# Latent attention with LoRA experts on eight cores: softmax sums by a matmul with ones, wide reciprocals, one buffer of guard squares, six exponential buffers

**Profile.** The page is one execution under the profiler, slowest core; times in us unless marked ns, Lnnn a source line. Parts: engine busy times, 40 slices in busy tenths (PEclk is TensorE's granted clock), DMA queues, the critical chain, the costliest instruction groups (busy, mean ns, idle before and its releaser), DMA issues.

```text
span 2651.2 us, 39576 instructions; the slowest of 8 cores (2630.3 to 2651.2 us)
## 1 busy us (share of the span) xinstructions
PE 2482.2 (94%) x13775; PEld 1173.0 (44%) x14010; DVE 1250.8 (47%) x1995; ACT 1045.0 (39%) x1192; POOL 161.6 (6%) x310
## 2 busy tenths in 40 slices
PE   1899998999999999999999998999999999999995
PEld 1555565344444444444444443444444444444442
DVE  3564124567666666666666667111551164113114
ACT  3555111666666666666666666000030023002103
POOL 0000000000000000000000000000000000000000
PEclk8888999999999999999999999999999999999998
DMA  9741713856545655565456551454674486347746
GB/s 216 183 184 64 132 37 50 107 81 90 77 72 78 90 73 74 78 90 81 72 74 90 79 72 64 158 167 153 212 238 153 143 256 220 112 143 231 231 141 207
DMA packets 62031, 336.25 MB, mean 127 GB/s; under 512 B 7432, under 2 KB 11792, under 8 KB 30736
## 3 DMA queue, kind: packets, MB, share of 16 engines
q0 software_dynamic: 43840, 248.67, 45.1%
q1 hardware_dynamic: 18000, 85.02, 10.0%
HBM read 422.93 MB, written 92.27 MB: 194 GB/s over the span
## 4 chain that ended last, share of the span: by engine, by line
PE 82%; ACT 7%; issue 4%; DVE 3%; DMA 3%; ACTq 0%; DVEq 0%; SPq 0%
PE psum L1179 32%; PE psum L839 8%; PE psum L784 7%; PE psum L434 6%; PE psum L857 6%; PE psum L844 5%; PE psum L806 4%; ACT pool L943 4%; PE psum L414 4%; PE psum L797 3%; DMA pool<-xb 2%; DVE pool L1000 2%; PE psum L386 1%; DMA pool<-x_kept 1%; PE psum L1198 1%
## 5 line engine op out<-in xcount | busy, mean ns | idle before, releaser
L1179 PE MATMUL psum<-pool 128*128 128x512 bf16 x4011 | 884.5, 379 | 4.5
L943 ACT ACTIVATE pool<-psum,pool 128x1024 bf16<-128x1024 f32 x512 | 562.0, 1115 | 389.7 <-PE psum L844 306.6
L1179 PEld LDWEIGHTS psum<-pool 128*128 128x128 bf16 x4096 | 398.4, 98 | 479.8 <-issue 4.5
L1000 DVE TENSOR_TENSOR pool<-pool 128x1024 f32<-128x1024 f32 (+2 forms) x480 | 586.6, 1222 | 30.9 <-ACT pool L943 9.8
L839 PE MATMUL psum<-pool 128*128 128x512 bf16 x1022 | 270.1, 379 | 49.1 <-ACT pool L943 48.3
L784 PE MATMUL psum<-pool 128*128 128x512 bf16 x1121 | 286.6, 379 | 5.1 <-ACT pool L896 0.7
L1364 DVE CAST pool<-psum 128x512 bf16<-128x512 f32 x62 | 41.1, 688 | 523.9 <-PE psum L1179 269.5
L1287 ACT CAST pool<-psum 128x512 bf16<-128x512 f32 x66 | 36.9, 585 | 617.6 <-PE psum L1179 321.5
L857 PE MATMUL psum<-pool 128*128 128x512 bf16 x931 | 246.2, 380 | 4.3 <-ACT pool L943 0.7
L434 PE MATMUL psum<-pool 128*128 128x384 bf16 x1024 | 174.6, 333 | 0.5 <-ACT pool L494 0.5
L784 PEld LDWEIGHTS psum<-pool 128*128 128x128 bf16 x1152 | 112.4, 98 | 138.0 <-issue 3.1
(11 more groups left out here) (171 smaller groups left out, 1672.1 us busy)
## 6 DMA issues: line engine op xcount, KB each, us to landing
pool<-wo_bf POOLq DMA_DIRECT2D x64, 1024.0 KB, 5.2
pool<-wbt_bf POOLq DMA_DIRECT2D x64, 1024.0 KB, 5.5
pool<-xb SPq DMA_DIRECT2D x32, 1024.0 KB, 7.1
wo_bf<-wo POOLq DMA_DIRECT2D x32, 1024.0 KB, 15.6
wbt_bf<-wbt POOLq DMA_DIRECT2D x32, 1024.0 KB, 15.4
pool<-wqb POOLq DMA_DIRECT2D x48, 384.0 KB, 10.4
pool<-xb SPq DMA_DIRECT2D x32, 512.0 KB, 9.6
out<-pool SPq DMA_DIRECT2D x32, 512.0 KB, 6.8
```

Of the source, the lines that this page charges most:

```text
L943: s.activation(out=PT_buf[i % 4][:], in_=bank(2 * (i % 2), 2), func=AF.Exp, bias=negB2[h % 2][:], scale=CSCALE).then_inc(s_exp)
L1000: v.tensor_tensor(out=acc_b[:] if kt == KT - 1 else acc_f[:], in0=PT_buf[(i - 1) % 4][:] if kt == 1 else acc_f[:], in1=PT_buf[i % 4][:], o ...
L1179: m = t.matmul(pbank(n, ti), out_all[:, k, ti * 128:(ti + 1) * 128], w_buf[q][:, k2, :], start=(k == 0), stop=(stage == "o" and k == NH - 1))
```

**Starting point.**

- median of 3 runs: 2661.77 us
- lowest, highest: 2656.27, 2663.25 us
- profiled execution, its own time: 2652.84 us
- its span (slowest core): 2651.2 us
- spans of the eight cores: 2630.3 to 2651.2 us
- PE busy: 2482.2 us (94%)
- DVE busy: 1250.8 us (47%)
- ACT busy: 1045.0 us (39%)
- chain that ended last: PE 82%, ACT 7%, issue 4%, DVE 3%, DMA 3%

**Computes.**

```
x = x + layernorm(attention(layernorm(x)))
x = x + layernorm(ffn(layernorm(x)))

attention, b = 4, s = 2048, 32 heads, ND = VD = 128, RD = 64:
    q  = rmsnorm(h @ w_qa) @ w_qb                 # per head 128 plain + 64 rotated
    kv = h @ w_kva; k_c = rmsnorm(kv[:512])       # per head k_nope, v = k_c @ w_kvb
    scores  = (q_nope . k_nope + rope(q) . rope(k)) * 192 ** -0.5
    attn    = softmax(scores)
    return (attn @ v) @ w_o

ffn: x @ W_base.T + b_base + top-2-of-8 LoRA experts of rank 16
```

**Patch.**

- The sum over partitions is one matmul per 512 queries, whose weights are the column of ones broadcast to 128x128, so that every partition receives the sum. There are two such units per head; the broadcast units by transposes are gone.
- VectorE takes the reciprocal of the 128x512 sums from PSUM into an SBUF buffer, and then multiplies with that buffer. The bank counts as read after the reciprocal; a new semaphore counts the multiplications.
- The guard's squares lie in two buffers, keys and queries side by side, and their sum takes two matmuls where it took four.
- ScalarE takes the squares of the next head after exponential 8 of a head, not after the last key unit.
- There are six buffers for exponentials where there were four.

```diff
--- before.py
+++ after.py
@@ -161,7 +161,6 @@
     magic = cc.take(128, [8], F32)
     gqa_b = cc.take(128, [QRK], F32)
     gkva_b = cc.take(128, [KVK], F32)
-    sq_krs = cc.take(RD, [S // 8], BF16)
     rotm_b = cc.take(128, [128], BF16)
     eps_ln = cc.take(128, [1], F32)
     ZLOW = (cc.off + 255) // 256 * 256
@@ -213,17 +212,17 @@
     q_rT = [vb.take(128, [2 * 512], BF16) for _ in range(2)]
     k_nT = [vb.take(128, [S], BF16) for _ in range(2)]
     v_sb = [vb.take(128, [KT * 2 * VD], BF16) for _ in range(2)]
-    PT_buf = [vb.take(128, [Q], BF16) for _ in range(4)]
+    NPT = 6
+    PT_buf = [vb.take(128, [Q], BF16) for _ in range(NPT)]
     acc_f = vb.take(128, [Q], F32)
     acc_b = vb.take(128, [Q], BF16)
     raw_f = vb.take(128, [Q], F32)
     qr_b = vb.take(128, [2, 512], BF16)
     ropet1 = vb.take(128, [512], BF16)
     ropet2 = vb.take(128, [512], BF16)
-    sq_s = vb.take(128, [S // 8], BF16)
-    sq_q = vb.take(128, [Q // 8], BF16)
-    sq_qrs = vb.take(RD, [Q // 8], BF16)
-    rsum_c = vb.take(128, [Q // 128], F32)
+    sq_n = vb.take(128, [S // 8 + Q // 8], BF16)
+    sq_r = vb.take(RD, [S // 8 + Q // 8], BF16)
+    rsum = [vb.take(128, [512], F32) for _ in range(2)]
     negB2 = [vb.take(128, [1], F32) for _ in range(2)]
     negB2b = vb.take(1, [2], BF16)
 
@@ -657,8 +656,8 @@
 
 
 
-    PIECES = {"q": QRK, "r": 1, "k": KVK, "v": 2 * KVK, "sum": 1, "bc": 1, "gsq": 1, "gb": 1}
-    PRESENT = {"q": NP, "r": NP, "v": NP, "k": NH, "gsq": NH, "gb": NH, "sum": NH, "bc": NH}
+    PIECES = {"q": QRK, "r": 1, "k": KVK, "v": 2 * KVK, "sum": 1, "gsq": 1, "gb": 1}
+    PRESENT = {"q": NP, "r": NP, "v": NP, "k": NH, "gsq": NH, "gb": NH, "sum": NH}
 
     def slots_of(h):
 
@@ -669,7 +668,7 @@
             [("q", p1, 1, 1), ("q", p1, 2, 0), ("q", p1, 2, 1)]
         kv = [("k", n, c) for c in range(4)] + [("v", p1, c if first else 4 + c) for c in range(4)]
         part = [(0, 0, 6), (0, 6, 12), (1, 0, 4), (1, 4, 8), (1, 8, 12), (2, 0, 4), (2, 4, 8), (2, 8, 12)]
-        small = [None, ("sum", h - 1), ("bc", h - 1, 0), ("bc", h - 1, 1), ("r", p1, 0) if first else None,
+        small = [None, ("sum", h - 1, 0), ("sum", h - 1, 1), None, ("r", p1, 0) if first else None,
                  ("gsq", n), ("r", p1, 1) if first else None, ("gb", n)]
         out = []
         for g in range(8):
@@ -680,13 +679,13 @@
     before_heads = [*[("k", 0, c) for c in range(4)], *[("v", 0, i) for i in range(8)],
                     ("q", 0, 0, 0), ("q", 0, 0, 1), ("r", 0, 0), ("q", 0, 1, 0), ("r", 0, 1), ("q", 0, 1, 1),
                     ("q", 0, 2, 0), ("gsq", 0), ("q", 0, 2, 1), ("gb", 0)]
-    after_heads = [("sum", NH - 1), ("bc", NH - 1, 0), ("bc", NH - 1, 1)]
+    after_heads = [("sum", NH - 1, 0), ("sum", NH - 1, 1)]
     slots = [slots_of(h) for h in range(NH)]
     ended = [[[u for u, _, to in slots[h][s] if to == PIECES[u[0]]] for s in range(KT)] for h in range(NH)]
     unit_order = before_heads + [u for h in range(NH) for s in range(KT) for u in ended[h][s]] + after_heads
     unit_no = {u: n for n, u in enumerate(unit_order)}
     unit_bank = {u: 6 + n % 2 for n, u in enumerate(before_heads)}
-    unit_bank.update({u: 6 if u[0] == "q" else 7 for u in unit_order[len(before_heads):-3]})
+    unit_bank.update({u: 6 if u[0] == "q" else 7 for u in unit_order[len(before_heads):-2]})
     unit_bank.update({u: 7 - n % 2 for n, u in enumerate(after_heads)})
     bank_before, seen = {}, {}
     for u in unit_order:
@@ -709,6 +708,7 @@
     s_acc = sem("exp_summed")
     s_pv = sem("pv_tile")
     s_raw = sem("pv_sbuf")
+    s_scaled = sem("pv_scaled")
     s_cast = [sem(f"bf16_block{i}") for i in range(2 * NOB)]
 
     unit_read = {}
@@ -806,23 +806,15 @@
                 m = t.matmul(out[:, e * 256:(e + 1) * 256], k_cT[:, k, kt * 128:(kt + 1) * 128],
                              wvb_buf[p % 2][:, k, :], start=(k == 0), stop=(k == KVK - 1))
         elif kind == "sum":
-            t.wait_ge(s_acc, acc_upto(16 * u[1] + 15))
-            for qb in range(8):
-                m = t.matmul(out[:, qb:qb + 1], acc_b[:, qb * 128:(qb + 1) * 128], ones_col[:],
-                             start=True, stop=True)
-        elif kind == "bc":
             _, h, c = u
-            t.wait_ge(*unit_read[("sum", h)])
-            for qb in range(4):
-                m = t.transpose(out[:, qb * 128:(qb + 1) * 128],
-                                rsum_c[:, 4 * c + qb:4 * c + qb + 1].to_broadcast([128, 128]), ident_f[:])
+            t.wait_ge(s_acc, acc_upto(16 * h + 15))
+            m = t.matmul(out, ones_col[:].to_broadcast([128, 128]), acc_b[:, c * 512:(c + 1) * 512],
+                         start=True, stop=True)
         elif kind == "gsq":
             t.wait_ge(s_sq, u[1] + 1)
             t.wait_ge(s_krsq, 1)
-            t.matmul(out[0:1, 0:256], ones_col[:], sq_s[:], start=True, stop=False)
-            t.matmul(out[0:1, 0:256], ones_col[0:RD, :], sq_krs[:], start=False, stop=True)
-            t.matmul(out[0:1, 256:384], ones_col[:], sq_q[:], start=True, stop=False)
-            m = t.matmul(out[0:1, 256:384], ones_col[0:RD, :], sq_qrs[:], start=False, stop=True)
+            t.matmul(out[0:1, 0:384], ones_col[:], sq_n[:], start=True, stop=False)
+            m = t.matmul(out[0:1, 0:384], ones_col[0:RD, :], sq_r[:], start=False, stop=True)
         else:
             t.wait_ge(s_negb, u[1] + 1)
             m = t.matmul(out[:, 0:1], ones_row[:], negB2b[:, 0:1], start=True, stop=True)
@@ -855,7 +847,7 @@
         t.wait_ge(s_exp, i + 1)
         for c in range(2):
             m = t.matmul(bank(4 + c), v_sb[p % 2][:, kt * 256 + j * 128:kt * 256 + (j + 1) * 128],
-                         PT_buf[i % 4][:, c * 512:(c + 1) * 512], start=(kt == 0), stop=(kt == KT - 1))
+                         PT_buf[i % NPT][:, c * 512:(c + 1) * 512], start=(kt == 0), stop=(kt == KT - 1))
         m.then_inc(s_pv)
 
     def att_pe(t):
@@ -899,8 +891,6 @@
         else:
             _, h, c = u
             s.copy(out=k_nT[h % 2][:, c * 512:(c + 1) * 512], in_=src).then_inc(s_ua)
-            if c == 3 and h >= 1:
-                act_squares(s, h)
 
     def act_squares(s, h):
 
@@ -910,10 +900,10 @@
         s.wait_ge(s_rope, 2 * p + 2)
         if h >= 1:
             s.wait_ge(s_unit, unit_no[("gsq", h - 1)] + 1)
-        s.activation(out=sq_s[:], in_=k_nT[h % 2][:, 0:S:8], func=AF.Square)
-        s.activation(out=sq_q[:], in_=q_nT[p % 2][j][:, 0:Q:8], func=AF.Square)
+        s.activation(out=sq_n[:, 0:S // 8], in_=k_nT[h % 2][:, 0:S:8], func=AF.Square)
+        s.activation(out=sq_n[:, S // 8:S // 8 + Q // 8], in_=q_nT[p % 2][j][:, 0:Q:8], func=AF.Square)
         for cq in range(2):
-            m = s.activation(out=sq_qrs[:, cq * 64:(cq + 1) * 64],
+            m = s.activation(out=sq_r[:, S // 8 + cq * 64:S // 8 + (cq + 1) * 64],
                              in_=q_rT[p % 2][RD * cq:RD * (cq + 1), j * 512:(j + 1) * 512:8],
                              func=AF.Square)
         m.then_inc(s_sq)
@@ -921,12 +911,12 @@
     def act_raw(s, h):
         s.wait_ge(s_pv, KT * (h + 1))
         if h >= 1:
-            s.wait_ge(*unit_read[("bc", h - 1, 1)])
+            s.wait_ge(s_scaled, 2 * h)
         s.copy(out=raw_f[:], in_=bank(4, 2)).then_inc(s_raw)
 
     def att_act(s):
         s.wait_ge(s_kcTev, KT)
-        s.activation(out=sq_krs[:], in_=k_ropeT[0:RD, 0:S:8], func=AF.Square).then_inc(s_krsq)
+        s.activation(out=sq_r[:, 0:S // 8], in_=k_ropeT[0:RD, 0:S:8], func=AF.Square).then_inc(s_krsq)
         for u in before_heads:
             if u[0] in ("q", "k"):
                 act_unit(s, u)
@@ -937,16 +927,18 @@
             for kt in range(KT):
                 i = KT * h + kt
                 s.wait_ge(s_smm, i + 1)
-                if i >= 4:
-                    s.wait_ge(s_pv, i - 3)
-                    s.wait_ge(s_acc, acc_upto(i - 4))
-                s.activation(out=PT_buf[i % 4][:], in_=bank(2 * (i % 2), 2), func=AF.Exp,
+                if i >= NPT:
+                    s.wait_ge(s_pv, i - NPT + 1)
+                    s.wait_ge(s_acc, acc_upto(i - NPT))
+                s.activation(out=PT_buf[i % NPT][:], in_=bank(2 * (i % 2), 2), func=AF.Exp,
                              bias=negB2[h % 2][:], scale=CSCALE).then_inc(s_exp)
                 for u in ended[h][kt]:
                     if u[0] in ("q", "k"):
                         act_unit(s, u)
                 if kt == 1 and h >= 1:
                     act_raw(s, h - 1)
+                if kt == 8 and h + 1 < NH:
+                    act_squares(s, h + 1)
         act_raw(s, NH - 1)
 
     def dve_unit(v, u):
@@ -973,12 +965,12 @@
                 v.wait_ge(s_pv, 2 * KT * (p - 1))
             v.tensor_copy(out=v_sb[p % 2][:, i * 512:(i + 1) * 512], in_=src).then_inc(s_uv)
         elif u[0] == "sum":
-            v.reciprocal(out=rsum_c[:], in_=src[:, 0:8]).then_inc(s_uv)
-        elif u[0] == "bc":
             _, h, c = u
```

(16 more changed lines are left out.)

**Forecast.** The prediction took TensorE to set the time in the attention heads. Bank waits of 145 to 175 us less 54 us of gains gave a net 90 to 120 us on 2662 us: 2762 us, range 2680 to 2815.

**Effect.** Slower: a run takes 4.0% more time than it did.

The changed kernel took 2765.79 us, median of 5 runs (2752.58 to 2791.09), beside 2661.77 us before: a ratio of 1.0399, 95% interval 1.0358 to 1.0440. It is slower by 4%. Executions in which the cores of one die show a lower clock and a longer span than those of the other are left out of every ratio in this document.

The account below looks back on a forecast made before the run.

Parts of the forecast that it names:

- this bank wait: Key units on TensorE: wait for bank 7 while VectorE's wide reciprocal reads it, 4.5 to 5.5 us per head.
- a straight line: VectorE's wide reciprocal: 7.5 ns a column from two narrow ones, giving 4.0 us for 512 columns, upper end of the estimate.
- The strongest rival: VectorE's reciprocal: increments are start-up cost, wide one some 0.7 us, no bank wait, about 2608 us; chance of faster 0.2.
- repeat count of 8: VectorE's reciprocal: the skill's iterated divide, said to fit the two narrow durations, though no row showed a wide one.
- TensorE's two waits a head: TensorE behind the two wide reciprocals: some 2.1 us at the first sum, 2.4 us or more at the second.
- The step that the second would be longer: Second sum of a head: TensorE waits 2.4 us or more, as VectorE has running sums to catch up with.
- The gains: TensorE in the attention heads: less matmul work and less idle time, 1.7 us x 32 = 54 us.
- 0.85 us a head of matmuls: TensorE per head: transposed broadcasts gone, two sum matmuls for eight tiny ones, two guard matmuls fewer, about 0.85 us.
- 0.85 us of waits ahead of the scores: TensorE's idle per head: moved squares and six exponential buffers take about 0.85 us off 1.4 us.

**Why the prediction was right.**

**Main cause.** The kernel became slower because VectorE's reciprocal of 128x512 takes 3.36 us and reads PSUM bank 7 all that time, while TensorE needs that bank for the next key unit 1.8 us after the sum matmul starts. TensorE stood idle 2.31 us at each of 60 such places, 138.4 us in all, and the whole kernel is 104 us slower. With the reciprocal replaced by a copy, and nothing else changed, the kernel took 0.983 of the time before instead of 1.040. Below, "the heads" is the time from the first to the last copy of a raw head output, 31 heads: 1150 us before, 1260 us after on average of the eight cores.

**The forecast of a slower kernel by this bank wait was right in mechanism and size.** It said 100 us slower, and 104 were measured. It put the reciprocal at 3.3 to 4 us, by a straight line through 178 ns for 4 columns and 208 ns for 8. The pace between 4 and 512 columns came out at (3358 - 178) / 508 = 6.3 ns a column, not 7.5, against 690 ns for a whole cast of 512. The strongest rival, that the increments are start-up cost and the wide one runs in some 0.7 us, was wrong. With a copy in the reciprocal's place, which has that pace, the time did come out at the rival's 2608 us within 9 us (0.983 of 2662 is 2617).

The Trainium skill (VectorE: DVE Perf Modes, First, the fixed hardware budget) says that the reciprocal iterates its divide with a repeat count of 8. The trace fits that, with 6.3 ns a column beside 1.3 for a cast. By the clock of 0.96 GHz that the same page gives under Specifications, 6.3 ns are an estimated 6 cycles a column, so the count of 8 is not the pace that was measured.

**TensorE's two waits a head were put at 2.1 us and at 2.4 us or more, 145 to 175 us in all.** Both measured 2.31 us, and all of them 138 us, which is below that range. The step that the second would be longer, because VectorE has running sums to catch up with, was wrong. TensorE was itself held up by the first wait, and VectorE's two running sums ended at 1014.20 (1011.65 and 2.55), just as the second reciprocal could start. It began 0.48 us after its sum matmul, and the first after 0.49 (14.19 less 13.71, 7.51 less 7.02).

**The gains were put at 54 us and measured 45.** The forecast was 0.85 us a head of matmuls and 0.85 us of waits ahead of the scores. With the copy in place of the reciprocal the heads took 1105 us against 1150. With the old sums kept, the other three parts gave 27 us of that, and the matmul with ones 18. The term that was too large is the wait: it fell from 44.6 to 27.5 us, 0.6 us a head. More than half of what remains stands behind the exponential that follows the squares, which in their new place still hold it up. The timeline of the kernel after:

```profile
1023.83 0.65 ACT L906 ACTIVATE pool<-pool 64x64 bf16<-64x64 bf16 x2
...
1024.50 1.11 ACT L933 ACTIVATE pool<-psum,pool 128x1024 bf16<-128x1024 f32 x1
...
1025.76 0.59 PE L831 MATMUL psum<-pool 128*128 128x512 bf16 x2 [0.67 <-ACT pool L933]
```

and of the kernel before, with the squares in their old place:

```profile
1016.91 0.59 PE L839 MATMUL psum<-pool 128*128 128x512 bf16 x2 [1.13 <-ACT pool L943]
```

The wait went from 1.13 us in nearly every head to 0.67 us in one and 0.45 in the next, and did not vanish: by an estimate 31 heads at 0.56 us are 17 of the 27.5 us that are left.

**A cost was missed, and it made up for terms that were too large.** On the core with the longest span the heads took 1265 us. The 1105 us of the run with the copy and the 138 us of waits for the reciprocal make 1243. The other 22 us are put down to matmuls at the lower clock. The timeline of the kernel after, and the granted clock of the same stretch (third column from the right):

```profile
1460.80 0.61 PE L836 MATMUL psum<-pool 64*128 64x512 bf16 x4
1463.72 1.86 PE L797 MATMUL psum<-pool 128*128 128x512 bf16 x4 [2.31 <-DVE pool L969]
1465.38 1.79 PE L849 MATMUL psum<-pool 128*128 128x512 bf16 x4
1467.01 1.03 PE L784 MATMUL psum<-pool 128*128 128x512 bf16 x4
```

```profile
1460.00:1465.00 5.00, 2.69 (x13) 0.78 (x11) 4.71 (x3) 1.64 (x2) 0.00 (x0) 0.85 0.00 0
1465.00:1470.00 5.00, 4.66 (x19) 1.59 (x17) 3.34 (x3) 1.95 (x3) 0.00 (x0) 0.81 0.00 0
```

The matmuls after this wait took 1.86 and 1.79 us where 1.03 is usual: they ran at 1.2 GHz, not 2.4. From start to start these two groups took 3.29 us where two at full clock take 1.72 (1012.84 less 1011.12), so 1.6 us were lost here, and 22 us would be some 14 such places out of 60; after most waits the matmuls ran at full clock. Over the heads the clock was 0.98 on this core and 0.99 on one where the heads took 1255 us, and 1.00 in the kernel before. The 22 us are a remainder, but the clock gives about as much: (1 - 0.98) x 1265 is 25.

So the sum on this core is 138 us of waits plus 22 us of clock less 45 us of gains, 115 us; the profiled spans differ by 113. The forecast had put the waits at 160 us less 54 of gains, and nothing for the clock. That its net came within 4 us is luck in part: the clock that it left out is about the size of what it had too much in the waits.

**What the forecast did not see is that the bank was only the first place where it shows.** When ScalarE copied the sums out of PSUM, so that bank 7 came free in 0.59 us, the kernel still took 1.030 of the time before. VectorE works in the order of its queue, and two reciprocals with their multiplications are 8.1 us of it within 11 us. The value units' casts, which also free bank 7, came late: TensorE waited up to 3.6 us for one and 66 us for all, and the clock over the heads fell to 0.96 on the core that took longest. With the second reciprocal moved behind the running sums of the next head, where the queue had been idle for 6 us, the same work left the kernel faster than before: 2609 us beside 2637. In the heads, the run with ScalarE's copies took 1221 us, the same with the move 1124, the one with no reciprocal 1105.

**The other three parts were worth more beside the wide reciprocals than without them.** With four buffers, the old guard and the squares in their old place the wide reciprocals cost 7.5%, not 4%, and the heads took 1341 us against 1260. With the old sums the same three parts were worth 27 us. Of the 81 us, 28 are TensorE's waits for exponentials (55.8 against 28.3), and most of the rest goes with the clock, 0.95 to 0.96 against 0.98 to 0.99. ScalarE's waits for running sums went to 202.8 us, from 81.5 before the change. Which share the buffers have was not separated from the other two.

**What to carry to other kernels.**

Ask of each VectorE operation on PSUM how long it holds the bank, and set that against the time until TensorE writes there next; a broadcast sum turns a reciprocal of 8 columns into one of 512, and a wide reciprocal takes five times as long as a cast of the same size. Freeing the bank earlier isn't enough if the same engine also frees the next one: look for what stands behind the long operation in that engine's order, and put the operation where the queue is idle. Or take the reciprocal before the broadcast, as the kernel before did: that is 208 ns of VectorE a head in place of 2 x 3358, and its small matmuls and transposes cost 18 us over the 31 heads. When costs are added up from rows, add the matmuls at half clock that follow some of the new waits.

**What the runs showed of the hardware that was not expected.**

- A float32 reciprocal of 128x512 took 3358 ns from PSUM and 3349 ns from SBUF: the source makes next to no difference, and the pace is 6.3 ns a column, where a first look at 4 and 8 columns gives 7.5.
- After some waits of 2.31 us two groups of TensorE's matmuls ran at 1.2 GHz, 1.86 and 1.79 us where 1.03 is usual; most waits of the same length had no such effect. Where TensorE waited up to 3.6 us (ScalarE copying the sums) the clock over the heads was down to 0.96, and where it waited up to 2.7 us in more places (four buffers) down to 0.95, which by (1 - 0.95) x 1346 is some 67 us. What sets which waits are followed by the lower clock is not shown.
- Waits add up by where they fall in another engine's order: the same two wide reciprocals a head left 66 us of waits behind value casts when they stood one after the other, and 2.7 us with the second one moved to an idle part of VectorE's queue.
